# Small bf16 matmuls on a constant tile in TensorE's waits of the first stage and at the head of the state space

### What is the reference?

```python
def _mamba_forward(x, W_in, conv_w, conv_b, W_xproj, W_dt, b_dt, A_log, D_param, W_out):
    xz = jnp.einsum('bld,ed->ble', x, W_in)
    xs, z = jnp.split(xz, 2, axis=-1)
    xc = xs.transpose(0, 2, 1)
    xc = lax.conv_general_dilated(xc, conv_w, (1,), [(D_CONV - 1, 0)], ..., feature_group_count=D_INNER)
    xs = jax.nn.silu(xc + conv_b[None, :, None]).transpose(0, 2, 1)
    dbl = jnp.einsum('bld,ed->ble', xs, W_xproj)
    dt, Bm, Cm = dbl[..., :DT_RANK], dbl[..., DT_RANK:DT_RANK + D_STATE], dbl[..., DT_RANK + D_STATE:]
    dt = jax.nn.softplus(jnp.einsum('blr,dr->bld', dt, W_dt) + b_dt)
    deltaA = jnp.exp(dt[..., None] * -jnp.exp(A_log))
    deltaBx = dt[..., None] * Bm[:, :, None, :] * xs[..., None]
    # h = deltaA * h + deltaBx along l;  y = sum over the states of h * C
    ...
    y = (ys + xs * D_param) * jax.nn.silu(z)
    return jnp.einsum('bld,od->blo', y, W_out)

x = x + _L0_conv_ref(_gn(x), ...)     # state space, then a norm over the channels
x = x + _L1_conv_ref(_gn(x), ...)     # 3x3 convolution
x = x + _L2_conv_ref(_gn(x), ...)     # attention
x = x + _L3_conv_ref(_gn(x), ...)     # shift and pointwise
```

### What does the change do?

A constant tile is set at the start, in the first 64 columns of a tile that later holds other things. `spin(n)` issues n matmuls of 128x128x128 in bf16 on it, into bank 7 or, with `to=6`, bank 6; nobody reads their results. There are five: 36 before the first weights are waited for, 36 after the first variance, 60 after the third variance, 60 after the first `dt`, and 70 after the third `dt`. The last one stands inside what was `turn(0, 0, lag=False)`, which is written out; the order of all other matmuls is as before.

```diff
+        FILL = R[:, 0:C]
...
+            v.memset(FILL.bitcast(F32), 1.0).then_inc(s["fill_set"], 1)
             link(v.memset(MHALF, -0.5))
...
+            def spin(n, to=7):
+
+                for k in range(n):
+                    mm(PS[:, to, (k % 4) * P:(k % 4 + 1) * P], FILL.bitcast(BF16), FILL.bitcast(BF16))
+
+            t.wait_ge(s["fill_set"], 1)
+            spin(36)
             t.wait_ge(s["packed_early"], 16)
             group(IN_A, 0, 1)
+            t.wait_ge(s["var_ready"], IN_A + 1)
+            spin(36)
             t.wait_ge(s["coef_ready"], IN_A + 1)
             project_x(0)
             group(IN_B, 1, 3)
...
             project_x(2)
             project_z(2)
+            t.wait_ge(s["var_ready"], IN_C + 1)
+            spin(60)
             group(IN_D, 6, PAIRS)
             for p in range(3, 6):
...
             dt(0, 0)
+            spin(60, 6)
             t.wait_ge(s["taps_done"], PAIRS)
             t.wait_ge(s["siluz_done"], PAIRS)
             states(0, 0, 0)
             dt(0, 1)
             states(0, 0, 1)
             t.wait_ge(s["silux_done"], PAIRS)
-            turn(0, 0, lag=False)
+            dt(1, 0)
+            spin(70, 6)
+            states(0, 1, 0)
+            states(0, 1, 1)
             t.wait_ge(s["wout_done"], 1)
             turn(0, 1)
```

More of the change, by code:

```diff
@@ L295, in build @@
         names = """packed_early packed wc_in prelu_in edges_done exp_a wdt_mm wout_done setup_done dve_step act_step pool_step
-            stat_ready mean_sq group_mm var_ready pow_done root_done coef_ready
+            stat_ready mean_sq group_mm var_ready fill_set pow_done root_done coef_ready
             g_ready xb_done xz_mm tap_done taps_done silux_done siluz_done
```

### What does the profiler show before the change?

How to read it: one execution, slowest core, us unless ns; L and a number is a source line. 1 busy time by engine, 2 the same in 40 slices (tenths; PEclk the granted TensorE clock), 3 DMA queues, 4 the chain that set the end, 5 groups by cost and what they waited for, 6 DMA issues and landing times.

```text
span 697.9 us, 8622 instructions
## 1 busy us (share of the span) xinstructions
PE 625.1 (90%) x2812; PEld 275.6 (39%) x2812; DVE 535.1 (77%) x857; ACT 429.5 (62%) x737; POOL 385.2 (55%) x243
## 2 busy tenths in 40 slices
PE   3795888888789989999989999999999999986996
PEld 1232332233353332234434444343444444335982
DVE  6996899999934465888858787887878888685547
ACT  2478689899644331235555765748476565787772
POOL 2454788887512140216939779595968979430000
PEclk9997999999999997999989999999999999998999
DMA  9000000000015482404003040300304020200006
GB/s 328 7 0 0 1 0 0 0 0 0 1 45 140 112 199 54 106 1 91 0 1 90 1 91 0 71 21 9 83 0 91 0 31 1 30 1 0 1 1 241
DMA packets 28533, 32.36 MB, mean 46 GB/s; under 512 B 16976, under 2 KB 17104, under 8 KB 28368
## 3 DMA queue, kind: packets, MB, share of 16 engines
q1 hardware_dynamic: 27056, 27.33, 15.3%
q10 hardware_dynamic: 1440, 4.55, 2.7%
HBM read 5.83 MB, written 4.19 MB: 14 GB/s over the span
## 4 chain that ended last, share of the span: by engine, by line
PE 58%; DVE 19%; issue 8%; ACT 7%; POOL 4%; DMA 1%; SPq 1%; DVEq 0%; POOLq 0%; ACTq 0%
PE PS L1723 15%; PE PS L1710 10%; PE PS L1688 9%; PE PS L1599 5%; DVE RB L476 3%; PE PS L1608 2%; PE PS L1677 2%; PE PS L1743 2%; DVE RB L552 2%; DVE PS L544 2%; DVE RB L851 2%; DVE RB L559 1%; PE PS L1850 1%; DVE SM L456 1%; DVE SM L692 1%
## 5 line engine op out<-in xcount | busy, mean ns | idle before, releaser
L692 DVE TENSOR_REDUCE SM<-PS 128x1 f32<-128x512 f32 x256 | 165.0, 683 | 65.3 <-PE PS L1688 64.7
L1154 ACT ACTIVATE RB<-PS 128x512 f32<-128x512 f32 x256 | 138.9, 594 | 88.0 <-PE PS L1710 86.9
L1391 POOL TENSOR_TENSOR RB<-RB 128x1024 f32<-128x1024 f32 x60 | 141.1, 2372 | 7.1 <-DVE RB L721 4.8
L1710 PE MATMUL PS<-R 98*128 98x512 f32 x256 | 95.5, 452 | 1.3 <-ACT RB L1154 1.3
L1688 PE MATMUL PS<-R 96*128 96x512 f32 x256 | 88.7, 418 | 6.9 <-DMA R<-R 3.2
L1723 PE MATMUL PS<-RB 128*64 128x512 f32 x320 | 85.4, 616 | 0.0
L1710 PEld LDWEIGHTS PS<-R 98*128 98x128 f32 x256 | 38.8, 189 | 83.4 <-ACT RB L1154 53.9
L1526 PE MATMUL PS<-RA,W 128*128 (+1 forms) x128 | 63.1, 636 | 8.7 <-DVE RB L552 5.3
L1688 PEld LDWEIGHTS PS<-R 96*128 96x128 f32 x256 | 48.7, 193 | 43.1 <-DVE SM L692 18.9
L1391 POOL TENSOR_TENSOR EX<-EX,RB 128x1024 f32<-128x1024 f32 x24 | 56.5, 2373 | 0.8
L1723 PE MATMUL PS<-RB,RA 128*64 128x512 f32 x192 | 52.7, 627 | 0.0
(11 more groups left out here) (186 smaller groups left out, 1111.7 us busy)
## 6 DMA issues: line engine op xcount, KB each, us to landing
R<-WS SPq DMA_DIRECT2D x72, 128.0 KB, 2.4
X<-x SPq DMA_DIRECT2D x8, 512.0 KB, 7.4
RB<-RB SPq DMA_DIRECT2D x32, 128.0 KB, 4.0
RB<-RB ACTq DMA_DIRECT2D x14, 280.5 KB, 4.1
out<-X SPq DMA_DIRECT2D x7, 512.0 KB, 2.7
R<-R SPq DMA_DIRECT2D x20, 128.0 KB, 2.4
W<-pack SPq DMA_DIRECT2D x1, 1072.0 KB, 11.6
R<-R ACTq DMA_DIRECT2D x4, 128.0 KB, 3.3
```

The lines of the kernel that those rows point to most:

```text
L692: v.tensor_reduce(MX[:, par, tile, h:h + 1], bank(2 + h), AX.X, ALU.max)\
L1154: act(slot[:, h * HALF:(h + 1) * HALF], bank(4 + h), ACT.Exp).then_inc(s["p_ready"], 1)
L1391: i = g.tensor_tensor(out, out, PT[j % SLOTS][par], ALU.add)
L1710: mm(bank(4 + h), stack(b, par, 1)[0:98, j * P:(j + 1) * P], stack(b, par, 0)[0:98, h * HALF:(h + 1) * HALF]).then_inc(s["t_mm"], 1)
```

### What were the times without the change?

| | |
|---|---|
| median of 3 runs | 696.53 us (693.73 to 700.42) |
| the profiled execution, its span | 697.9 us |
| its granted TensorE clock, mean | 0.972 |
| busy in the span: PE, DVE, ACT, POOL | 90%, 77%, 62%, 55% |
| chain that ended last | PE 58%, DVE 19%, issue 8%, ACT 7%, POOL 4% |
| 0 to 50 us: DVE busy in each 10 us | 6.87, 7.52, 9.62, 8.94, 9.79 us |
| 50 to 70 us: DVE busy in each 10 us | 7.96, 5.67 us |
| 80 to 160 us: DVE busy in each 10 us | 9.44 to 9.63 us |
| granted clock at 30 to 40, 50 to 60, 60 to 70, 70 to 80 us | 0.83, 0.75, 0.84, 0.90; 1.00 in the rest of the first 160 us |

### Did it help?

The kernel needs nearly the same time, 0.38% less.

| | before | changed |
|---|---|---|
| median of 20 runs each | 698.85 us (692.78 to 701.18) | 695.41 us (690.31 to 698.79) |
| ratio of the times, 95% interval | | 0.9962 (0.9944 to 0.9979) |
| the profiled execution, its span | 697.9 us | 694.6 us |
| its mean granted clock | 0.972 | 0.977 |

The gain by the ratio is 0.38% of 698.85, 2.7 us, with an interval from 1.5 to 3.9 us; the two medians differ by 3.4. The forecast 692.5 us started from a median of 696.53 over three runs; as a gain it was 4.0 us.

What follows compares the result with a forecast made beforehand. The prediction took VectorE to set the pace, TensorE mattering only where VectorE waits for it. Gains of 1.9 + 0.6 + 1.5 = 4.0 us took 696.5 to 692.5 us, range 687.5 to 697.5.

Steps and rivals of the forecast that it cites:

- First projection: First stage: projection at 3.75 us, ahead of the group matmul VectorE awaits up to 2.2 us; gain about 1.9 us.
- they fit, barely: Added matmuls at full speed: 36 take 2.2 us in a 3.28 wait, 60 3.7 in 4.22, 70 4.3 in 4.64.
- the way to the other side: Added matmuls run at the low level, about 0.12 us each; 60 and 70 overrun their waits; time near 702 us.
- Pair 3: Slow projections of pair 3 cost VectorE at most 0.8 us of waits for ScalarE's first tap; 0.6 counted.
- Head of the state space: Eight state instructions at 68.75 take 5.32 instead of 3.60 us, on the path; 1.7 us, counted as 1.5.
- the state matmuls behind the 60: Matmuls after the first taps_done: off the path, which there goes through ScalarE (5.2 us of waits).
- The saving should be carried to the end.: Nothing after the first block changes, so the 4.0 us should reach the end: 692.5 us, below 1%.

Runs made afterwards that it cites:

- GpSimd's wait: GpSimd waits for VectorE's last statistics before adding pair 2's bias and normalizing pair 4: 693.36 us on the changed kernel, 697.26 us on the kernel before.
- The two halves of the change: Changed kernel with only the first stage's added groups (36, 36, 60): 696.1 us; with only those at the state space's head (60, 70): 697.05 us.

### Why was the prediction right in kind and too large in size?

**The cause of the gain.** The added matmuls keep TensorE busy in its waits, so its clock is mostly granted at 2.4 instead of 1.2 GHz behind them, and the matmuls that VectorE waits for there take less time: the first eight state instructions after the first scan 3.70 us instead of 5.32, the first projection 1.99 instead of 3.75. With the same added matmuls four columns wide instead of 128, in the same places, the kernel took 700.14 us (ratio 1.0028, 1.0003 to 1.0052), and those eight instructions 5.47 us. The whole is 2.7 us (1.5 to 3.9) of 698.85, within 1%, as forecast; the forecast gain of 4.0 us is just outside that interval. The forecast time of 692.5 us is 2.9 below the measured 695.41, and 2.3 of that is the median over three runs that it started from, 696.53 where twenty gave 698.85.

**First projection, forecast 1.9 us.** This is the term that was mis-sized most, and the step that failed. The prediction priced the second 36 matmuls at the high level, 2.2 us in a wait of 3.28 ("they fit, barely"), so that the whole saving on the projection would reach VectorE. In the changed kernel's trace they took 3.80 us: they ran at the low level themselves. VectorE got its group mean 1.23 us earlier (12.84 instead of 14.07). Over the traces, it got it at 14.07 to 14.63 us in six kernels without that group at full width, 14.3 in the mean, and at 12.72 to 14.35, 13.1 in the mean, in seven that have both groups of 36 as in the change: 1.2 us. In six of the seven the 36 took 3.45 to 4.02 us and only in one 2.18.

What an overrun costs depends on when GpSimd has the first pair ready. In the changed kernel's trace it was ready at 10.46 us (9.92 before, 0.54 later because of a DMA of x), and the 36 held the projection only 0.1 us longer. In two other traces it was ready at 9.8 and 9.9 us, and the 36 pushed the projection to 10.98 and 11.19; in the second of these the projection itself took 3.00 us and nothing was gained.

The danger was in the prediction as the way to the other side, for all groups at once; it came about for the second, and for a part of the last (4.94 us for 70, which still ended 0.1 us after the scans). The first 36 end at 4.57 us, the clock is high from 4.0 us, and it falls again at 7.4, so here they didn't carry it to the second group. In another trace they did: high from 5.7 us without a fall, and the second 36 took 2.18. With the second 36 left out the kernel took 695.26 us, which can't be told from 695.41; what this group is worth in the time stays open.

**Pair 3 (the first projection behind the last group matmul), forecast 0.6 us.** In the profiled run this was nothing: the projection still took 2.51 us, with the clock low from 31.3 to 34.7 us in spite of the 60 matmuls that ended at 27.9. That was this run's luck: in seven other traces with this group the projection took 1.96 or 1.97 us, and in all six without it, or with it four columns wide, 2.9 to 3.8. With the group left out the kernel took 696.42 us. The size of 0.6 was right for a trace like the one of before, where 25.66 us pass from the last group matmul to the first state matmuls; it is 25.04 with the clock high. It is more where the low stretch is longer (26.8 us without the group), and nothing in one trace with the matmuls four columns wide (24.90 us, though the projection took 3.45).

**What VectorE lost again.** In the changed kernel's trace a product of 128x2 elements took 1.14 us instead of 0.16 just before the last group matmul, which ate 1.0 of the 1.23 us. It stood behind an operation of GpSimd and ended with it, at 29.70 us. With GpSimd's two operations made to wait, both of VectorE's products took 0.16 us. The 1.14 us case is in one trace only, so it explains that trace, where the first state matmuls start just 0.25 us earlier than before, and not the median. Over the traces, they start at 55.3 to 57.5 us, 56.1 in the mean, in five kernels without the three added groups of the first stage (one of them has them four columns wide, one has GpSimd's wait), and at 53.8 to 55.4, 54.3 in the mean, in four that have them as in the change: about 1.8 us where the prediction had 2.5, from few traces that differ among themselves by as much.

**Head of the state space, forecast 1.5 us.** Nearly right. From the first state matmuls to the next stage's statistics it takes 180.9 us instead of 182.2, 1.2 us less. All of it is there by the second scans, as VectorE's wait of 1.1 us for the states is gone, and it stays: in the eight traces with the 70 at full width each pair of scans of this block stands at the same distance from the first state matmuls within 0.05 us up to 120.6 us, 1.2 to 1.3 us ahead of before. The place is on the path: with 140 matmuls there instead of 70, the stretch took 183.2 us and VectorE waited 1.62 us for TensorE. The prediction called the state matmuls behind the 60 off the path; without the 60 the kernel took 696.67 us, and in its trace the 70 matmuls and the states behind them were as fast as with them, and the scans stood at the same distance from the first state matmuls, so that was right. With the 1.8 us of the first stage this makes 3.0 us beside the 2.7 that were measured; of the 1.0 us that the forecast had too much, 0.7 lies in the first stage.

**"The saving should be carried to the end."** It is, but it drowns. The profiled spans differ by 3.3 us, and only 1.5 of it is there at the convolution's statistics (236.35 instead of 237.83 us). 1.6 us come later, where the convolution stage has 6.8 us at the low level instead of 10.2, a stage that the change doesn't touch. The two halves of the change, timed apart, gave 1.5 us (ratio 0.9978) and 0.8 us (0.9989), and neither interval excludes zero. What the prediction didn't see is that the time of this kernel spreads by over 7 us with such stretches: among 35 runs of the kernel before, one with a mean clock of 0.982 took 693.87 us and the six with 0.970 took 700.68 to 701.3. Three later waits, of 3.17, 2.33 and 3.63 us, are where most of that lies. Filling these three alone gave 691.02 us (ratio 0.9894, 0.9853 to 0.9935; six runs between 689.47 and 692.02, beside eleven of the kernel before between 692.2 and 701.04), over twice the gain of the change; with the change and GpSimd's wait too it gave 686.9 us (0.9837, 0.9813 to 0.9860).

### What carries over to other kernels?

Search the whole trace for places where the granted clock falls, weigh each by what the matmuls behind it lose and whether anybody waits for them, and fill the waits of the dense stages first: here they were worth 7 us and those of the first block 3. Price fillers at the low level where the engine has been idle before, and let them reach up to the work they are for; one that ends early can be lost, and one that runs over can delay the path. Where the clock makes runs spread by 7 us, judge a change of 3 us by marks within the traces as well as by medians.

### What did the runs show of the hardware?

- **The granted clock falls behind quite short waits, and for how long differs from run to run.** Waits of 3.17, 2.33 and 3.63 us were followed by 10.2, 6.8 and 6.8 us at 1.2 GHz in one trace; the same first wait, 3.08 us there, by 3.4 us in another. Filled down to 0.35, 0.49 and 0.35 us, none was. The Trainium skill (TensorE: Matmul & The Clock Gate, Part 1: The HAM clock gate) calls the point of the first rise run-variable; the traces agree: in seven kernels that begin alike, with both groups of 36, the first rise came at 3.9 to 13.3 us, and in four that begin without added matmuls at 13.7 to 16.0.
- **Added matmuls cost 58 ns at the high level and 106 to 112 at the low.** 60 took 3.51 us; 36 took 3.80 and, with the clock low throughout, 4.02.
- **Many narrow matmuls don't hold the clock.** 70 of four columns (27 ns each) ended 3.76 us before the states, which took 5.47 us.
- **A tiny two-input product of VectorE can take 1.14 us.** The Trainium skill (SBUF — State Buffer, section SBUF: two separate sides) says that a VectorE operation with two SBUF inputs and a GpSimd operation that reads SBUF exclude one another for a whole instruction. The trace agrees for the first of the two products, in all ten traces where GpSimd doesn't wait (0.73 or 0.74 us, ending with GpSimd's operation). The second starts 0.05 to 0.06 us after GpSimd's next operation in all ten; it took 1.14 us in the changed kernel's trace and 0.16 in the nine others, where GpSimd's operation took about 0.01 to 0.02 us more. What decides it stays open.
